# First layer of a two-layer block: the v tile convolved two rows at a time, in four other steps, and two turned tiles copied ahead of products

**Trace summary.** How to read it: one execution, slowest core, us unless ns; L and a number is a source line. 1 busy time by engine, 2 the same in 40 slices (tenths; PEclk the granted TensorE clock), 3 DMA queues, 4 the chain that set the end, 5 groups by cost and what they waited for, 6 DMA issues and landing times. The chain is left out here.

```text
span 3734.7 us, 57781 instructions
## 1 busy us (share of the span) xinstructions
PE 3368.3 (90%) x20584; PEld 2679.9 (72%) x20584; DVE 3274.5 (88%) x3386; ACT 2807.7 (75%) x3929; POOL 2894.4 (78%) x1288
## 2 busy tenths in 40 slices
PE   0599999999999999999999769999999998999996
PEld 0487777777777777777777648887777775777773
DVE  6779999999998999999999966665699999799998
ACT  0179999999998999999999922222788886788884
POOL 1169989999999999898999845655688887788884
PEclk9999999999999999999999879999999999999998
DMA  9712122121214122212211169998133333333332
GB/s 368 281 42 81 66 76 83 67 76 66 74 66 113 66 77 71 77 66 76 83 66 58 39 215 377 386 374 341 70 150 152 152 149 124 129 128 144 138 135 106
DMA packets 207773, 504.66 MB, mean 135 GB/s; under 512 B 13413, under 2 KB 96437, under 8 KB 207157
## 3 DMA queue, kind: packets, MB, share of 16 engines
q1 hardware_dynamic: 183572, 439.23, 32.2%
q10 hardware_dynamic: 16768, 58.83, 3.9%
q0 software_dynamic: 7200, 3.54, 0.5%
HBM read 310.45 MB, written 155.71 MB: 125 GB/s over the span
## 5 line engine op out<-in xcount | busy, mean ns | idle before, releaser
L899 DVE SCALAR_TENSOR_TENSOR banks<-u,taps,banks 128x1024 f32<-128x1024 f32 x1344 | 1647.7, 1284 | 106.6 <-ACT banks L726 100.7
L850 POOL TENSOR_TENSOR pool_y<-pool_y,product 128x1024 f32<-128x1024 f32 x512 | 1225.7, 2394 | 155.1 <-ACT product L726 93.7
L1705 POOL TENSOR_TENSOR p_x<-p_x,f_product 128x1024 f32<-128x1024 f32 (+1 forms) x272 | 616.5, 2267 | 188.1 <-ACT f_product L1619 143.3
L726 ACT ACTIVATE product<-u,taps 128x1024 f32<-128x1024 f32 x640 | 732.0, 1170 | 6.2 <-POOL pool_y L850 6.2
L606 PE MATMUL banks<-x_high,wq_high 128*128 128x512 f32 x1728 | 727.0, 421 | 0.0
L606 PE MATMUL banks<-x_high,wq_low 128*128 128x512 f32 x1728 | 685.0, 396 | 0.0
L606 PE MATMUL banks<-x_low,wq_high 128*128 128x512 f32 x1728 | 684.3, 396 | 0.0
L1759 DVE SCALAR_TENSOR_TENSOR banks<-f_u,taps,banks 128x1024 f32<-128x1024 f32 (+1 forms) x510 | 627.5, 1230 | 14.1 <-ACT banks L1619 4.1
L715 ACT ACTIVATE u<-banks,bias 128x512 f32<-128x512 f32 x576 | 405.7, 704 | 137.5 <-PE banks L606 137.5
L606 PEld LDWEIGHTS banks<-x_low,wq_high 128*128 128x128 f32 x1728 | 326.5, 189 | 79.9
L1233 POOL TENSOR_TENSOR low<-loaded,high 128x1024 fp32r<-128x1024 f32 x96 | 228.7, 2410 | 191.2 <-ACT high L1173 191.2
(11 more groups left out here) (209 smaller groups left out, 6391.5 us busy)
## 6 DMA issues: line engine op xcount, KB each, us to landing
st_x<-in_x SPq DMA_DIRECT2D x32, 1536.0 KB, 11.4
loaded<-v_scratch SPq DMA_DIRECT2D x32, 1536.0 KB, 12.9
p_x<-in_x SPq DMA_DIRECT2D x32, 1536.0 KB, 15.3
x_scratch<-p_x ACTq DMA_DIRECT2D x32, 1536.0 KB, 12.9
loaded<-x_scratch SPq DMA_DIRECT2D x32, 1536.0 KB, 9.7
p_x<-x_scratch SPq DMA_DIRECT2D x30, 1536.0 KB, 6.8
out<-p_x SPq DMA_DIRECT2D x30, 1536.0 KB, 5.6
a_x<-in_x SPq DMA_DIRECT2D x29, 1536.0 KB, 7.3
```

The lines of the kernel that those rows point to most:

```text
L726: return nc.scalar.activation(image(to), shifted(t, tap), ACT.Copy, scale=taps[:, t, tap:tap + 1])
L850: nc.gpsimd.tensor_tensor(to, to, product[:, ADDED.index((e, i)) % PRODUCTS], ALU.add).then_inc(pooled, 1)
L899: nc.vector.scalar_tensor_tensor(image(to), shifted(t, tap), taps[:, t, tap:tap + 1], image(acc[d % 2]), ALU.mult, ALU.add).then_inc(done, 1)
L1705: nc.gpsimd.tensor_tensor(to, to, product[:, i % PRODUCTS, 0:height(c) * W], ALU.add).then_inc(pooled, 1)
```

**Old kernel.**

| | before |
|---|---|
| median of 3 runs | 3726.02 us (3725.85 to 3737.79) |
| profiled execution | 3736.47 us, span 3734.7 us |
| busy over the span | PE 90%, VectorE (DVE) 88%, GpSimd (POOL) 78%, ScalarE (ACT) 75% |
| busy from 400 to 700 us, in layer 0 | PE 283.83, DVE 289.71, ACT 282.04, POOL 272.92 us of 300 |
| granted TensorE clock there | 1.00 of full speed |
| L778, copy of one row of `lead_y` | 128 columns, mean 277 ns |
| L770, copy of a half turned tile | 512 columns, mean 600 ns |

**Task.**

```python
# layer 0: x = x + L0(_gn(x)), with _gn a group norm
qkv = jnp.einsum('bchw,oc->bohw', x, w_qkv)      # 1x1 projection, 384 -> 1152 channels
qkv = _dwconv3x3(qkv, w_dw)                      # 3x3 depthwise convolution, 9 taps a channel
q, k, v = jnp.split(qkv, 3, axis=1)
q = _l2norm(q); k = _l2norm(k)                   # 8 heads of 48 channels
attn = jnp.einsum('bhcn,bhdn->bhcd', q, k) * temperature
# ... four top-k softmaxes of attn, applied to v, projection, residual; then layer 1
```

**Change tried.** TensorE convolves the `LEAD` tile two image rows (256 columns) at a time, at steps 3, 6, 7 and 9 in place of 2, 3, 4, 6, 7, 8, 9 and 10; ScalarE keeps two rows with one copy. At steps 14 and 17, ScalarE copies the turned tile ahead of the step's products, where it came after them; the `square` stays behind them.

```diff
-            LEAD_AT = [2, 3, 4, 6, 7, 8, 9, 10]
+            LEAD_AT = [3, 6, 7, 9]
+            LEADS = len(LEAD_AT)
...
+            KEPT_FIRST = (14, 17)
...
-            gram_ps, lead_ps = banks[:, 7, 0:PAIRS * HC], banks[:, 7, PAIRS * HC:PAIRS * HC + W]
+            gram_ps, lead_ps = banks[:, 7, 0:PAIRS * HC], banks[:, 7, PAIRS * HC:PAIRS * HC + 2 * W]
...
-                def convolve_lead(b, c, r):
-                    g = b * C + c
+                def convolve_lead(b, c, n):
+                    g, r = b * C + c, 2 * n
...
-                    after(pe, lead_kept, g * R + r)
+                    after(pe, lead_kept, g * LEADS + n)
...
-                        last = nc.tensor.matmul(lead_ps, lead_diag[:, i, :], u[:, LEAD, r + tap // 3, tap % 3:tap % 3 + W],
+                        last = nc.tensor.matmul(image(lead_ps), lead_diag[:, i, :],
+                                                u[:, LEAD, r + tap // 3:r + 2 + tap // 3, tap % 3:tap % 3 + W],
...
-                                multiply_gram(*at(b, c, back), p, (b * C + c) * R + sum(n < j for n in LEAD_AT))
+                                multiply_gram(*at(b, c, back), p, (b * C + c) * LEADS + sum(n < j for n in LEAD_AT))
...
-                    nc.scalar.copy(lead_y[:, r * W:(r + 1) * W], lead_ps).then_inc(lead_kept, 1)
+                    nc.scalar.copy(lead_y[:, 2 * n * W:2 * (n + 1) * W], lead_ps).then_inc(lead_kept, 1)
...
+                        d, i, back = TURN_AT.get(j, (0, 0, 0))
+                        kept = at(b, c, back) if j in TURN_AT else None
+                        if kept and j in KEPT_FIRST:
+                            keep_turned(*kept, d, i)
+                        for e, n, back in PRODUCT_AT.get(j, []):
                             if at(b, c, back):
-                                pool_product(*at(b, c, back), e, i)
+                                pool_product(*at(b, c, back), e, n)
                         if j in LEAD_AT:
                             keep_lead(b, c, LEAD_AT.index(j))
-                        if j in TURN_AT:
-                            d, i, back = TURN_AT[j]
-                            if at(b, c, back):
-                                keep_turned(*at(b, c, back), d, i)
-                                if i == 0:
-                                    square(*at(b, c, back), d)
+                        if kept and j not in KEPT_FIRST:
+                            keep_turned(*kept, d, i)
+                        if kept and i == 0:
+                            square(*kept, d)
```

More of the change, by code:

```diff
@@ L550, in carry_lead @@
                 def carry_lead(b, c):
-                    sp.wait_ge(lead_ready, (b * C + c + 1) * R)
+                    sp.wait_ge(lead_ready, (b * C + c + 1) * LEADS)
                     sp.wait_ge(products, nth_added(b, c, LEAD, len(LEAD_ADDED) - 1) + 1)
@@ L608, in project @@
                     last.then_inc(up_ready, 1)
-                def convolve_lead(b, c, r):
-                    g = b * C + c
-                    if r == 0:
+                def convolve_lead(b, c, n):
+                    g, r = b * C + c, 2 * n
+                    if n == 0:
                         pe.wait_ge(u_written, g * STEPS + 2)
-                    after(pe, lead_kept, g * R + r)
-                    if first_chunk(b, c) and r == 0:
+                    after(pe, lead_kept, g * LEADS + n)
+                    if first_chunk(b, c) and n == 0:
                         pe.wait_ge(gram_cleared, 1)
-                    if r == 0:
+                    if n == 0:
                         after(pe, gram_added, g - 1)
                     for i, tap in enumerate(LEAD_TAPS):
-                        last = nc.tensor.matmul(lead_ps, lead_diag[:, i, :], u[:, LEAD, r + tap // 3, tap % 3:tap % 3 + W],
+                        last = nc.tensor.matmul(image(lead_ps), lead_diag[:, i, :],
+                                                u[:, LEAD, r + tap // 3:r + 2 + tap // 3, tap % 3:tap % 3 + W],
                                                 start=(i == 0), stop=(i == len(LEAD_TAPS) - 1))
@@ L632, in turn, with multiply_gram @@
                     last.then_inc(turned_ready, 1)
-                def multiply_gram(b, c, p, lead_rows):
+                def multiply_gram(b, c, p, leads):
                     g = b * C + c
@@ L640, in multiply_gram @@
                         pe.wait_ge(gram_cleared, 1)
-                    pe.wait_ge(lead_kept, lead_rows)
+                    pe.wait_ge(lead_kept, leads)
                     for r in range(R):
@@ L673, in _ @@
                     turn(*end, 3, i)
-                multiply_gram(*end, 1, B * C * R)
+                multiply_gram(*end, 1, B * C * LEADS)
                 for d in (4, 5):
@@ L677, in _ @@
                         turn(*end, d, i)
-                multiply_gram(*end, 2, B * C * R)
-                multiply_gram(*end, 3, B * C * R)
+                multiply_gram(*end, 2, B * C * LEADS)
+                multiply_gram(*end, 3, B * C * LEADS)
             @block.scalar
@@ L771, in keep_turned, with keep_lead @@
                                    ).then_inc(turned_kept, 1)
-                def keep_lead(b, c, r):
+                def keep_lead(b, c, n):
                     g = b * C + c
-                    act.wait_ge(lead_ready, g * R + r + 1)
-                    if r == 0:
+                    act.wait_ge(lead_ready, g * LEADS + n + 1)
+                    if n == 0:
                         after(act, v_stored[0], g * 16)
-                    nc.scalar.copy(lead_y[:, r * W:(r + 1) * W], lead_ps).then_inc(lead_kept, 1)
+                    nc.scalar.copy(lead_y[:, 2 * n * W:2 * (n + 1) * W], lead_ps).then_inc(lead_kept, 1)
                 def chunk(b, c, s):
@@ L792, in chunk @@
                                 pool_centre(*at(b, c, back), e)
-                        for e, i, back in PRODUCT_AT.get(j, []):
+                        d, i, back = TURN_AT.get(j, (0, 0, 0))
[3 more added lines that the diff above has]
+                        for e, n, back in PRODUCT_AT.get(j, []):
                             if at(b, c, back):
-                                pool_product(*at(b, c, back), e, i)
+                                pool_product(*at(b, c, back), e, n)
                         if j in LEAD_AT:
                             keep_lead(b, c, LEAD_AT.index(j))
-                        if j in TURN_AT:
-                            d, i, back = TURN_AT[j]
-                            if at(b, c, back):
-                                keep_turned(*at(b, c, back), d, i)
-                                if i == 0:
-                                    square(*at(b, c, back), d)
+                        if kept and j not in KEPT_FIRST:
+                            keep_turned(*kept, d, i)
+                        if kept and i == 0:
+                            square(*kept, d)
                         if j in HIGH_AT and following(b, c):
@@ L842, in convolve @@
                         if i == 0 and e == LEAD:
-                            pool.wait_ge(lead_kept, (g + 1) * R)
+                            pool.wait_ge(lead_kept, (g + 1) * LEADS)
                         elif i == 0:
```

**Predicted.** The prediction took VectorE as the floor of a chunk, waiting 1.9 us for ScalarE's centre taps. Winning back 1.4 us in each of 31 chunks gave 43 us, so 3683 us, between 3662 and 3714.

**After the run.** New time over old: 0.984, so faster.

The kernel after takes 3669.23 us (median of 4 runs, 3663.36 to 3676.08) against 3726.32 us (3725.85 to 3737.79) for the kernel before: a ratio of 0.984, 95% interval 0.9815 to 0.9866, 57 us less. The profiled execution of after spans 3674.3 us, 60.4 us less than that of before.

A forecast was written before the change was run, and what follows sets the result against it.

The forecast's parts named there:

- VectorE as the floor, waiting for three centre taps a chunk: Layer 0: VectorE sets a chunk's floor, waiting only for ScalarE's centre taps at steps 7, 10 and 13, 1.9 us a chunk.
- No work removed on TensorE: TensorE's lead rows: two rows should cost about 2.1 us, as much as two steps of one; the change removes waiting.
- TensorE some 2 us ahead at step 6: With one double step at 3, copy waits of 2.1 us a chunk go, so TensorE enters step 6 some 2 us ahead.
- Turned tiles copied ahead of products matter little: ScalarE's copies ahead of products were to matter little, as ScalarE never idles there; no size given.
- 1.4 us won of at most 1.9 us a chunk, 43 us in all: VectorE's centre-tap waits: at most 1.9 us a chunk can be won back, 1.4 taken; 43 us over 31 chunks.
- the centre of step 10: ScalarE's centre tap at step 10 was to stay a little late, so 1.4 of 1.9 us a chunk was taken.
- The way to the other side: Before step 10, TensorE loses its lead and an extra 1.0 us a chunk falls on VectorE: 3757 us; chance of slower 0.06.

**Why the prediction was right, and where a size was off.**

**The main cause.** TensorE's head start is how long before ScalarE's eviction of a step TensorE has finished projecting that step. TensorE lost it to waits for copies: it wrote single convolved rows of the `LEAD` tile into one bank, and ScalarE had to copy each row out before TensorE could go on in that bank. Without the head start ScalarE's centre taps, which VectorE needs to start on a tile, came late three times a chunk: VectorE waited 18.6 us for them from 400 to 1000 us before, and has no such wait after. With the pairs at steps 3, 6, 7 and 9 alone the kernel took 3669.45 us, with the whole change 3669.23 us, against some 3727 us before. With the old single rows at the old eight steps, and only their copies at steps 2 to 4 moved up in ScalarE's order, it took 3696 us, and 3680 us when the copy of step 4 too stood right behind the eviction. So about 48 of the 58 us come from those round trips, without one instruction less. TensorE's start on the lead rows of step 6 came 0.26 us before ScalarE's eviction of that step in the kernel before, 0.39 and 1.17 us in these two, and 2.6 us after the change; the times fall in that order.

**VectorE as the floor, waiting for three centre taps a chunk: right.** From 400 to 700 us it was busy 289.7 of 300 us before and 299.1 after.

**No work removed on TensorE: right.** The prediction put two rows at about 2.1 us, as two steps of one; the double step took 2.16 us from start to start. ScalarE's copies were to save 0.2 us a chunk; by start-to-start spacing eight of one row take 1.16 us (0.145 each) and four of two rows 1.08 us (0.27 each), so the saving is 0.1 us.

**TensorE some 2 us ahead at step 6: right in size, but only in part for the reason given.** It measured 2.6 us. The prediction counted only waits, 2.1 us a chunk, and among them those of weight loads, which cost TensorE less than they show: at step 3 the weight load waited 0.35 us, and the matmuls showed no idle time. From the start of step 3's projection to the lead rows of step 6 TensorE took 14.41 us before (619.83 to 634.24) and 12.60 us with single rows whose copies all stood right behind the evictions (601.67 to 614.27), so the waits were worth 1.8 us. After the change it took 12.51 us (606.38 to 618.89). So what the pairs add lies ahead of step 3: there is no row at step 2 any more, which took 1.22 us in the kernel with single rows (600.09 to 601.31). The prediction counted that row where it comes back, at steps 6 to 10, but not where it goes; that the 2 us came out so close is in part luck.

The Trainium skill says in "PSUM — Partial Sum Buffer", section "PSUM bank collisions raise a hardware error", that two engines must not touch one bank in the same partitions at once, whatever the columns. No run here shows a collision. What the kernel pays for keeping the engines apart is in the trace: the gram sums share bank 7 with the lead rows, and before, the gram product of step 5 waited 8.6 us in 600 us for ScalarE's copy out of that bank.

**Turned tiles copied ahead of products matter little: right.** Alone these copies took TensorE's 12.5 us of waits for turned copies away in 600 us and left the kernel at 3727.47 against 3727.57 us.

**1.4 us won of at most 1.9 us a chunk, 43 us in all: the size was off, on the low side.** This is the term that missed: it measured 2.2 us a chunk. The ceiling itself was too low: it counted the idle time that the waits show (0.60, 0.83 and 0.49 us), while the tiles with a wait took 0.70, 0.92 and 0.59 us longer than those without one, 2.2 us. And the centre of step 10 was not late: after the change it ends at 637.14 us, and VectorE needs it for the third of the seven additions that start at 634.82 us, some 2.4 us later, so it is in time by about 0.1 us. A chunk fell from 60.36 to 58.13 us. Over the steady chunks this is more than 60 us; some 5 us are given back where the second image begins: one chunk there takes 67.9 us against 66.4 before, and its two neighbours together 1.8 us beyond the steady 58.13. The profiles differ by 60.4 us, the medians by 57.

**The way to the other side.** The prediction feared 3757 us if TensorE could not keep its lead, since three double steps before step 10 hold 1.0 us more than five single ones. With the first pair at step 4 the lead was not kept: the head start was 0.26 us, a chunk took 61.5 us, 1.1 us more than before, and the kernel 3763 us. There the lead went in another way than feared, by a stop of 1.88 us for a turned tile's copy and a projection at half the clock behind it. So pairs do not gain at every place; how much of this loss is the place's and how much the clock's, no run separates.

The last 11 us lie between single rows copied first (3680 us) and the pairs (3669 us). From the first to the last time that VectorE adds up the gram sums, once a chunk, the traces have 1797.9 and 1786.9 us, which is all of it: 0.42 us in a steady chunk, 0.17 of them for the copy that was moved ahead of the centre of step 4, and 0.25 for a late centre at step 13. That the smaller head start (1.17 against 2.6 us) makes this last centre late is argued, not shown by a run of its own.

**What to carry to other kernels.**

When three engines are nearly full and take turns, look for the step at which the feeder last had a lead, and for the small round trips just before it: a result that must be copied out before the next one can be written costs the lead, and the wait shows several steps later, on another engine. Before regrouping work, try the cheap part of it: the copy earlier in its engine's order brought four fifths of the gain here. Place a regrouped block where its copy has time: one step later turned a gain of 58 us into a loss of 36 us here. And measure a stall by the spacing of the work around it, as its idle time alone is too small (here 1.9 us of idle time for 2.2 us lost).

**What the runs showed of the hardware.**

TensorE's granted clock fell to half, 1.2 GHz, after a stop of about 2 us. With the first pair at step 4, TensorE was busy 0.77 and 1.35 us in the two stretches of 2 us around its wait for a turned copy, and then ran at 0.50 for the next one, and the same came back in the next chunk. With the pair at step 3, a stop of 1.98 us ahead of a gram product left the clock at 1.00, as the row of that product and three stretches around it show:

```profile
597.66 0.92 PE L651 MATMUL banks<-qkT 128*48 128x48 f32 x32 [1.98 <-issue]
```

```profile
594.00:596.00 2.00, 1.69 (x8) 1.01 (x6) 2.00 (x2) 2.00 (x3) 1.86 (x2) 1.00 0.00 0
596.00:598.00 2.00, 0.34 (x15) 0.37 (x17) 2.00 (x4) 1.87 (x3) 1.87 (x1) 1.00 0.21 66
598.00:600.00 2.00, 2.00 (x36) 1.76 (x31) 2.00 (x3) 2.00 (x4) 1.99 (x1) 1.00 0.00 0
```

So an engine that runs too far ahead and then idles can lose more than its idle time: here the projection behind the stop took 1.5 us longer. Why one stop brought the clock down and the other, as long, did not stays open. The Trainium skill, "TensorE: Matmul & The Clock Gate", section "What's actually happening", has the clock gate with just these two levels, half and full, set by how busy the engine has been; the 0.50 and 1.00 above agree. The stretches just before and just after the one at 0.50 show 0.84 and 0.81, means with a change of the clock in them.
